# A decoder layer on one core: loads, tables and PSUM homes of the attention setup rearranged

## The chip, the cores and the metric

The kernel runs on one core of one Trainium2 chip. The metric is the device time of one execution in microseconds (us). Engines: TensorE (PE; PEld is its weight load), VectorE (DVE), ScalarE (ACT), GpSimd (POOL) and SyncE (SP), which issues DMAs. ScalarE and GpSimd issue DMAs too.

## The reference

A decoder layer on x of shape (16, 128, 256), in three parts, each with a residual and a layer norm:

```
importance = x @ Wi + bi                  # one number per token
mask       = the 32 most important of the 128 tokens of a batch
q = x @ Wq + bq;  k = (x @ Wk + bk) * mask;  v = (x @ Wv + bv) * mask
attn = softmax(q k^T / 4) over all 128 keys, 16 heads of 16
x = layernorm(x + (attn v) @ Wo + bo)
x = layernorm(x + long convolution of ctx, times x, per head)
x = layernorm(x + shared MLP + the two best of 16 expert MLPs)
```

Masked keys have score 0 and value 0, so only 32 keys per batch need scores; the other 96 add a known share to the softmax's denominator.

## The kernel before, in words

Each engine has its own program, written out by hand; semaphores order them. An engine works through its program in order, and so does each DMA queue's issuer. The change touches the setup ahead of the attention loop, the first 50 us.

**Loads.** SP (L434 to L439) issues `rowb` (three rows of 256, broadcast to 128 partitions: Wi, bo, bv), `colb` (bq, bk, bi as columns), the tables `cst` (identity, triangle, iota, head mask, ones), then x in four quarters `xall` of 512 KB, then `cstb` (bf16 tables for the expert ranking, used much later). It then waits for all four parts of xT (`x_in[1]` at 32) before it loads the rest of `cst` and the first context heads. ScalarE issues wq and xT[0], waits for quarter 0 of x, and issues xT[1], wk, wv, wo. xT[2] and xT[3] come into the same two buffers once queries(0) and queries(1) are done.

**VectorE** (from L896) zeroes `pick` and `vbd` (the block-diagonal value matrices, with a column of ones for the softmax's denominator), makes constants `half` and the scaled bias `bqs`, and signals `setup` three times. It makes 16 dot products of x with Wi, adds bi, and signals `imp_done`. After TensorE has turned the importances it finds the 32 largest (four rounds of max and match_replace), makes `chosenT`, and from its turned and counted form the selection matrices `pick`.

**TensorE** (from L535): `queries(g)` computes four batches' queries as two 128x512 results; each f32 matmul appears in the trace as two passes, so there are eight. Its order is: queries(0), turn importances, queries(1), turn and count the mask, 32 gather matmuls (L565) that pick the chosen tokens of x, eight transposes of the `picked` rows (L572), queries(2), keys (L582), values (L589, with the bias as a one-row matmul, L590), queries(3), and then the attention: scores(0), turn_scores(0), scores(1), weigh(0) and so on, and the loop `step(b)`, in which one turn has weigh, project, turn_x1, turn_scores, scores and turn_attn for different batches.

PSUM homes before: queries use the pairs `p_k8` (g even) and `p_t`/`p_x2` (g odd); gathered rows use `p_k8`; turned rows `p_y` and `p_o`; keys `p_t`/`p_x2`; values the pair `p_qs`, whose second bank `p_s` is also the home of scores and, earlier, of the turned mask. Since values fill `p_qs`, scores(0) must wait until they are placed in `vbd`, half by VectorE and half by ScalarE (`place_values`, L415).

**ScalarE** copies queries out of PSUM with bias and scale (`queries_all`, L1271), the second half of the gathered rows, the second half of the turned rows, the keys, its half of the values, and then queries(3). Only then does the attention start on it.

**GpSimd** zeroes `kerp`, prepares the convolution's kernel table in DRAM (`kerd`), loads gate and shared weights, adds bo to x (`residual`), makes block-diagonal keys (`blocks`, L1485), and after the third of these issues four large DMAs (L1526) that zero 9.2 MB in DRAM for the expert stage.

In the loop, ScalarE writes each batch's normed x1 (`x1_out`), SP stores it to DRAM (L445), and `x1_out(b)` waits for the store of b-2.

Of the kernel before, what the change touches and what calls it, by code (L numbers as in the profile page):

```python
# [9 lines left out]
ALU = mybir.AluOpType  # L10
ACT = mybir.ActivationFunctionType
# [51 lines left out]
def decoder_layer(nc, x, constb, xT, ctxd, ker, skip, Wq, Wk, Wv, Wo, cols, rows, consts, gate, w13, w2, sw13, sw2, out):  # L63
    with ExitStack() as ctx:
# [6 lines left out]
        def sem(name):  # L71
            return ctx.enter_context(nc.semaphore(name))
# [153 lines left out]
        p_s = p_qs[:, 1, :]  # L226
        p_valq = p_qs[:, :, :].rearrange("p a (c s) -> p (a c) s", c=C)
        p_t = ps("p_t", [P, GROUPS, S])
# [22 lines left out]
        p_ye = p_t[:, 0:2, :].rearrange("p g s -> p (g s)")  # L251
        p_qall = [[p_kv[:, :], p_8[:, :]], [p_t[:, :, :].rearrange("p g s -> p (g s)"), p_x2[:, :]]]
        p_picked = [p_kv[:, :].rearrange("p (q d) -> p q d", q=2), p_8[:, :].rearrange("p (q d) -> p q d", q=2)]
# [7 lines left out]
        xall_in = [sem(f"xall_in{q}") for q in range(4)]  # L261
        wq_in = sem("wq_in")
        cstb_in = sem("cstb_in")
        late_in = sem("late_in")
# [168 lines left out]
        def _(sp):  # L433
            sp.dma_start(rowb[:, :, :], rows.rearrange("(o a) d -> o a d", o=1).to_broadcast([P, 3, D])).then_inc(cst_in, 16)  # L434
            sp.dma_start(colb[:, :], cols).then_inc(cst_in, 16)
            sp.dma_start(cst[:, 0:C_PAIR], consts[:, 0:C_PAIR]).then_inc(cst_in, 16)
            for q in range(4):
                sp.dma_start(xall[:, q * 4:q * 4 + 4, :], x_v[:, q * 4:q * 4 + 4, :]).then_inc(xall_in[q], 16)
            sp.dma_start(cstb[:, :], constb).then_inc(cstb_in, 16)  # L439
            sp.wait_ge(x_in[1], 32)  # L440
# [95 lines left out]
        def _(pe):  # L536

            def queries(g):

                if g == 0:  # L540
                    pe.wait_ge(wq_in, 16)
                pe.wait_ge(x_in[g % 2], 16 + 16 * (g // 2))
                if g == 2:
                    pe.wait_ge(picked_out, 2)
                for m in range(C):
                    for c in range(C):
                        last = pe.matmul(p_qall[g % 2][m], wq[:, c, m * P:(m + 1) * P], xg[g % 2][:, c, :],
                                         start=(c == 0), stop=(c == C - 1))
                last.then_inc(qall_done, 1)
            pe.wait_ge(cst_in, 48)  # L550
            queries(0)
            pe.wait_ge(imp_done, 1)
            pe.transpose(p_y[0:B, 0:P], imp[:, :], ident).then_inc(impT_done, 1)
# [9 lines left out]
            for q in range(4):  # L563
# [3 lines left out]
                if q % 2 == 1:  # L567
                    last.then_inc(gathered, 1)
            pe.wait_ge(picked_out, 2)
            for c in range(C):  # L570
                for q in range(4):
                    last = pe.transpose(p_sel[c][:, q * P:(q + 1) * P], picked[:, q, c * P:(c + 1) * P], ident)  # L572
                last.then_inc(turned, 1)
            pe.wait_ge(w_in, 48)
            pe.wait_ge(cstb_in, 16)
            queries(2)
# [8 lines left out]

            for n in range(B // 4):
                o = p_val[n // 2][:, n % 2, :]
                for c in range(C):
                    pe.matmul(o, xsel[:, c, n * P:(n + 1) * P], wv[:, c, :], start=(c == 0), stop=False)  # L589
                last = pe.matmul(o, cst[0:1, C_ONES:C_ONES + P], rowb[0:1, 2, :], start=False, stop=True)  # L590
            last.then_inc(val_done, 1)
            pe.wait_ge(key_out, 1)
            queries(3)
            pe.wait_ge(val_out, 2)
            pe.wait_ge(qall_out, 4)

            def scores(b, j):

                pe.wait_ge(kbd_ready, b + 1)
                if not (known(b) and b < 1):  # L600
                    pe.wait_ge(shifted_ready, b)
                for c in range(C):
                    last = pe.matmul(p_s[:, c * 256:(c + 1) * 256], qall[:, c, b * S:(b + 1) * S], kbd[j][:, c, :, :],  # L603
                                     start=True, stop=True)
                last.then_inc(s_done, 1)
# [31 lines left out]
            def turn_x1(b, j):  # L637
# [5 lines left out]
                last.then_inc(x1T_done, 1)  # L643

            scores(0, 0)
            turn_scores(0, 0)
            scores(1, 1)
            weigh(0, 0)
            turn_scores(1, 1)
# [81 lines left out]

            pe.wait_ge(gate_in, 16)

            def rank_of(g):
# [152 lines left out]
        def _(v):  # L887
            done = [0]

            def chain(ins):  # L890

                ins.then_inc(dve, 1)
                done[0] += 1
                v.wait_ge(dve, done[0])

            v.memset(pick[:, :, :, :], 0.0)  # L896
            v.memset(vbd[:, :, :, :, :], 0.0).then_inc(setup, 1)
            v.wait_ge(setup, 1)
            for r in range(4):
                v.memset(vbd[32 * r:32 * r + 32, :, :, r, HD:HD + 1], 1.0)  # L900
            v.memset(half[:, 0:1], EPS)
# [3 lines left out]
            v.memset(half[:, 1:2], -0.5).then_inc(setup, 1)  # L905
            v.wait_ge(cst_in, 48)
            v.tensor_scalar(bqs[:, :], colb[:, 0:C], SCALE, None, ALU.mult).then_inc(setup, 1)
            for b in range(B):
                if b % 4 == 0:
                    v.wait_ge(xall_in[b // 4], 16)  # L910
                last = v.tensor_tensor_reduce(junk[:, b, :], xall[:, b, 0:D], rowb[:, 0, :], 1.0, 0.0, ALU.mult, ALU.add,
                                              imp[:, b:b + 1])
            chain(last)
            v.tensor_scalar(imp[:, :], imp[:, :], colb[:, 4:5], None, ALU.add).then_inc(imp_done, 1)
            v.wait_ge(impT_done, 1)
            chain(v.tensor_copy(impT[:, 0, :], p_y[0:B, 0:P]))
# [15 lines left out]
            v.wait_ge(gathered, 1)  # L932
            v.tensor_copy(picked[:, 0:2, :], p_picked[0]).then_inc(picked_out, 1)
            v.wait_ge(turned, 1)
# [319 lines left out]
        def _(a):  # L1254
# [5 lines left out]
            load_x(0)  # L1260
            a.wait_ge(xall_in[0], 16)
            load_x(1)
# [4 lines left out]
            def queries_all(g):  # L1267

                a.wait_ge(qall_done, g + 1)
                for c in range(C):  # L1270
                    last = a.activation(qall[:, c, g * 4 * S:(g + 1) * 4 * S], p_qall[g % 2][c], ACT.Identity,  # L1271
                                        bias=bqs[:, c:c + 1], scale=SCALE)
                last.then_inc(qall_out, 1)
# [12 lines left out]
            last.then_inc(key_out, 1)  # L1286
            a.wait_ge(val_done, 1)
            for n in (2, 3):
                for r in range(4):
                    last = place_values(a.copy, n, r)  # L1290
# [175 lines left out]
        def _(g):  # L1466

            g.memset(kerp[:, :], 0.0).then_inc(ker_zero, 1)
            g.wait_ge(ker_zero, 1)
            g.dma_start(kerp[:, D:2 * D], ker).then_inc(ker_in, 16)  # L1470
# [38 lines left out]
            for q in range(4):  # L1509
                g.wait_ge(xall_in[q], 16)  # L1510
            residual(0, 0)
            residual(1, 1)
# [212 lines left out]
```

## Time and profile before

| | us |
|---|---|
| median of 3 runs (410.41 to 411.38) | 411.34 |
| the profiled execution | 408.59 |
| its span in the trace | 406.8 |
| TensorE busy | 353.2 |
| VectorE / ScalarE / GpSimd busy | 222.0 / 176.2 / 219.4 |

The span is the time between the first and last recorded event of the profiled execution. An engine's busy share is a mean over the whole span; the slices and the chain of waits show where it is waited for. "PEclk" is the clock granted to TensorE as a share of full speed: 1.00 is 2.4 GHz and 0.50 is 1.2 GHz.

### The profile page before, as it was taken

The page shows a single profiled execution, that of the slowest core. Times are in us where ns is not written, and L with a number is a line of the kernel's source. Part 1 is how long each engine was busy: PE and PEld are TensorE (multiplying, and loading weights), DVE is VectorE, ACT ScalarE, POOL GpSimd, SP SyncE. Part 2 cuts the span into 40 slices and gives each one's busy share as a digit, 9 for nine tenths or more (in the row PEclk, how much of TensorE's full clock was granted, in tenths as well). Part 3 has the DMA queues.
Part 4 walks back from the last instruction along what each step waited for, and adds up shares of the span by engine and source line. Part 5 has one row for each costly group of instructions (what it writes and reads, how often), then busy time and mean ns, then how long its engine had stood idle before and what let it go on. Part 6 is the DMA issues. An engine that isn't in the chain of part 4 may idle for free.

```text
span 406.8 us, 7050 instructions
## 1 busy us (share of the span) xinstructions
PE 353.2 (87%) x2129; PEld 259.5 (64%) x2129; DVE 222.0 (55%) x627; ACT 176.2 (43%) x497; POOL 219.4 (54%) x353
## 2 busy tenths in 40 slices
PE   1779889899958999999998999996999999997670
PEld 0265479799736878888886777763667667664220
DVE  6810359878717777887765342222455555553181
ACT  0213425666632344334462222221667776775043
POOL 3200187667646667766626977760344544554282
PEclk9999989999989999999996999998999999998997
DMA  8940049931134344443241489647988999872693
GB/s 246 366 123 2 0 170 363 366 136 40 34 100 103 110 118 127 122 119 97 79 87 37 112 245 247 211 156 85 176 157 179 177 169 157 199 143 79 200 330 105
DMA packets 88763, 61.76 MB, mean 152 GB/s; under 512 B 60328, under 2 KB 82136, under 8 KB 88728
## 3 DMA queue, kind: packets, MB, share of 16 engines
q1 hardware_dynamic: 80328, 35.34, 37.7%
q0 software_dynamic: 6736, 22.84, 18.2%
q10 hardware_dynamic: 1664, 3.15, 2.1%
q8 instruction: 18, 0.29, 0.3%
q14 instruction: 17, 0.14, 0.1%
HBM read 22.48 MB, written 26.24 MB: 120 GB/s over the span
## 4 chain that ended last, share of the span: by engine, by line
PE 60%; POOL 16%; DMA 10%; issue 6%; DVE 3%; SPq 2%; ACT 2%; ACTq 0%; POOLq 0%
PE p_t L840 8%; POOL xsd L1644 7%; PE p_o L697 7%; PE p_qs L818 6%; PE p_k L818 6%; PE p_k L679 3%; DMA x1d<-x1r 3%; PE p_k L681 3%; PE p_k L680 3%; PE p_qs L603 3%; DMA xall<-in_x_dram 3%; PE p_qs L828 2%; PE p_qs L634 2%; PE p_k L565 2%; PE p_o L619 2%
## 5 line engine op out<-in xcount | busy, mean ns | idle before, releaser
L1651 POOL DMA_INDIRECT ypd<-room,idw x47 | 45.1, 960 | 58.5 <-ACT room L1438 57.9
L840 PE MATMUL p_t<-roomy 88*128 x282 | 39.0, 274 | 1.5 <-ACT room L1438 1.5
L1644 POOL DMA_INDIRECT xsd<-w13room,pos x32 | 31.0, 968 | 9.7 <-issue 8.5
L1485 POOL TENSOR_TENSOR kbd<-shared_room,cst 128x512 f32<-128x512 f32 x16 | 16.7, 1049 | 30.2 <-ACT shared_room L1285 20.9
L1542 POOL TENSOR_TENSOR room<-ctxr 128x768 f32<-128x768 f32 x16 | 27.3, 1704 | 7.7 <-PE p_k L681 7.7
L840 PEld LDWEIGHTS p_t<-roomy 88*128 88x128 bf16 x282 | 26.7, 97 | 5.8 <-issue 2.2
L727 PE MATMUL p_qs<-sw13s,xp 128*128 128x352 bf16 x96 | 30.1, 324 | 0.0
L727 PE MATMUL p_k<-sw13s,xp 128*128 128x352 bf16 x96 | 30.1, 324 | 0.0
L818 PE MATMUL p_k<-w13room,xp 128*128 x144 | 26.3, 320 | 3.7 <-DMA xp<-xsd 3.3
L818 PE MATMUL p_qs<-w13room,xp 128*128 x138 | 25.4, 321 | 1.6 <-DMA xp<-xsd 0.9
L801 PE MATMUL p_o<-sw2s,shT 128*128 128x256 f32 (+1 forms) x96 | 24.3, 390 | 0.6 <-ACT shT L1414 0.6
L1135 DVE TENSOR_TENSOR sh<-probs,p_qs 128x352 f32<-128x352 f32 x16 | 8.3, 521 | 29.3 <-ACT probs L1394 29.3
L1357 ACT COPY x2T<-p_x 128x256 f32<-128x256 f32 x16 | 5.9, 372 | 41.8 <-PE p_x L706 41.8
L1438 ACT ACTIVATE room<-p_t,idw 128x256 f32<-128x256 f32 x47 | 22.3, 474 | 2.8 <-PE p_t L840 2.7
L818 PEld LDWEIGHTS p_k<-w13room,xp 128*128 128x128 bf16 x144 | 12.8, 98 | 13.8 <-issue 8.6
L1200 DVE TENSOR_TENSOR room<-room,p_k 128x176 f32<-128x176 f32 x24 | 8.1, 338 | 24.5 <-ACT room L1422 24.5
L801 PEld LDWEIGHTS p_o<-sw2s,shT 128*128 128x128 f32 (+1 forms) x96 | 18.3, 198 | 3.6 <-ACT shT L1414 0.9
L1210 DVE TENSOR_TENSOR roomy<-roomy 88x256 bf16<-88x256 f32 x47 | 19.8, 421 | 1.2 <-ACT roomy L1430 1.2
L818 PEld LDWEIGHTS p_qs<-w13room,xp 128*128 128x128 bf16 x138 | 12.4, 99 | 12.1 <-issue 7.2
L1200 DVE TENSOR_TENSOR room<-room,p_qs 128x176 f32<-128x176 f32 x23 | 7.8, 337 | 21.6 <-ACT room L1422 21.6
L1206 DVE TENSOR_TENSOR roomy<-p_qs,roomy 88x256 f32<-88x256 f32 x47 | 19.4, 413 | 0.1
L619 PE MATMUL p_o<-shared_room,probs 128*128 128x68 f32 x128 | 17.1, 278 | 2.0 <-ACT probs L1304 2.0
(246 smaller groups left out, 906.2 us busy)
## 6 DMA issues: line engine op xcount, KB each, us to landing
xsd<-room POOLq DMA_DIRECT2D x3, 2352.0 KB, 15.7
w13room<-ypd SPq DMA_DIRECT2D x16, 256.0 KB, 5.9
ctxr<-in_ctx_dram SPq DMA_DIRECT2D x16, 192.0 KB, 3.1
w13room<-in_w_dram SPq DMA_DIRECT2D x16, 176.0 KB, 3.2
xsd<-room POOLq DMA_DIRECT2D x1, 2156.0 KB, 27.7
w13room<-in_xT_dram ACTq DMA_DIRECT2D x4, 512.0 KB, 5.6
xall<-in_x_dram SPq DMA_DIRECT2D x4, 512.0 KB, 9.4
toe<-kerd SPq DMA_DIRECT2D x16, 128.0 KB, 3.2
```

What stands on the lines that cost most here:

```text
L619: last = pe.matmul(o_v[:, g, :, :], probs[:, g, :], vbd[:, one(b), g, :, :].rearrange("p o r d -> p (o r) d"), start=True, stop=True)
L697: last = pe.matmul(p_back[:, c * P:(c + 1) * P], shares(prod[j], c, s), ident, start=(s == 0), stop=(s == DIAG + TURNS - 1), is_transpose= ...
L727: last = pe.matmul((p_a, p_b)[k], xp[j][:, q * C + c, :], sw13s[:, c, k * SI:(k + 1) * SI], start=(q == 0 and c == 0), stop=(q == 2 and c ...
L801: last = pe.matmul(p_z, shT[0:n, k, :], sw2s[0:n, k, :], start=(k == 0), stop=(k == 2))
L818: last = pe.matmul(p_ab[k % 2], xp[k][:, q * C + c, :], w13s[:, c, bass.ds(e, 1), :].rearrange("p o n -> p (o n)"), start=(q == 0 and c == ...
L840: last = pe.matmul(p_ye, hp[j][:, q, k, :], w2s[:, bass.ds(e, 1), k, :].rearrange("p o n -> p (o n)"), start=(q == 0 and k == 0), stop=(q ...
L1206: v.tensor_tensor(hrest[k % 2][:, :, :], p_hid, hp[k][:, 0, :, :], ALU.subtract).then_inc(hrest_ready, 1)
L1210: v.tensor_tensor(hp[k][:, 2, :, :], hrest[k % 2][:, :, :], hp[k][:, 1, :, :], ALU.subtract).then_inc(hparts_ready, 1)
L1438: a.activation(ys[k][:, :], p_ye, ACT.Copy, scale=idw[:, t, 1:2]).then_inc(ys_ready, 1)
L1542: last = g.tensor_tensor(part(o, 0, oc, (HB, 3), (1, HB)), part(k, 0, kc, (0, 3), (1, HB)), part(k, 0, kc, (B, 3), (1, HB)), ALU.mult)
L1644: g.indirect_dma_start(xsd, bass.IndirectOffsetOnAxis(pos[:, n:n + 1], 0), parts32[:, b, :], None).then_inc(scattered[k], 16)
L1651: g.indirect_dma_start(ypd, bass.IndirectOffsetOnAxis(idw[:, t, 0:1].bitcast(U32), 0), ys[k][:, :], None).then_inc(ys_stored[k], 16)
```

## The change

Loads on SP are put in another order: row 0 of `rowb` (Wi), the four quarters of x, `cst`, `colb`, rows 1:3 of `rowb`, `cstb`; ScalarE's xT[1] is issued after quarter 1 of x instead of quarter 0. Zeroing `vbd` and its ones go from VectorE to GpSimd, ahead of the kernel table's loads. `bqs` is made after the importances. Queries get PSUM homes of their own: queries(2) in `p_qs`, queries(3) in `p_y`/`p_o`; values move to `p_k8`. The transposes of picked rows start for quarters 0 and 1 while the second half is copied. The value bias is one 512-column matmul per pair of value blocks and comes first. scores(0) comes between values and queries(3), and turn_scores(0) and scores(1) ahead of the wait for the placed values. The wait for `cstb` moves to just before the expert ranking.

```diff
-        p_valq = p_qs[:, :, :].rearrange("p a (c s) -> p (a c) s", c=C)
+        p_valq = p_k8[:, :, :].rearrange("p a (c s) -> p (a c) s", c=C)
...
+                  [p_qs[:, 0, :], p_s], [p_y[:, :], p_o[:, :]]]
...
@@ sync
-            sp.dma_start(rowb[:, :, :], rows...[P, 3, D]).then_inc(cst_in, 16)
-            sp.dma_start(colb[:, :], cols).then_inc(cst_in, 16)
-            sp.dma_start(cst[:, 0:C_PAIR], consts[:, 0:C_PAIR]).then_inc(cst_in, 16)
+            sp.dma_start(rowb[:, 0:1, :], row(0, 1)).then_inc(wi_in, 16)
             for q in range(4):
                 sp.dma_start(xall[:, q * 4:q * 4 + 4, :], x_v[:, q * 4:q * 4 + 4, :]).then_inc(xall_in[q], 16)
+            sp.dma_start(cst[:, 0:C_PAIR], consts[:, 0:C_PAIR]).then_inc(cst_in, 16)
+            sp.dma_start(colb[:, :], cols).then_inc(cst_in, 16)
+            sp.dma_start(rowb[:, 1:3, :], row(1, 3)).then_inc(row_in, 16)
             sp.dma_start(cstb[:, :], constb).then_inc(cstb_in, 16)
@@ tensor
                 if g == 2:
-                    pe.wait_ge(picked_out, 2)
+                    pe.wait_ge(maskT_copied, 1)
+                if g == 3:
+                    pe.wait_ge(xsel_out, C)
...
-            pe.wait_ge(cst_in, 48)
             queries(0)
+            pe.wait_ge(cst_in, 32)
             pe.wait_ge(imp_done, 1)
...
-            pe.wait_ge(picked_out, 2)
+            pe.wait_ge(picked_half, 1)
+            for q in range(2):
+                for c in range(C):
+                    turn_picked(q, c)
+            pe.wait_ge(picked_out, 1)
             for c in range(C):
-                for q in range(4):
-                    last = pe.transpose(p_sel[c][:, q * P:(q + 1) * P], picked[:, q, c * P:(c + 1) * P], ident)
+                for q in range(2, 4):
+                    last = turn_picked(q, c)
                 last.then_inc(turned, 1)
...
-            for n in range(B // 4):
-                o = p_val[n // 2][:, n % 2, :]
-                for c in range(C):
-                    pe.matmul(o, xsel[:, c, n * P:(n + 1) * P], wv[:, c, :], start=(c == 0), stop=False)
-                last = pe.matmul(o, cst[0:1, C_ONES:C_ONES + P], rowb[0:1, 2, :], start=False, stop=True)
+            pe.wait_ge(row_in, 16)
+            for k in range(2):
+                pe.matmul(p_val[k], cst[0:1, C_ONES:C_ONES + P], rowb[0:1, 2:3, :].to_broadcast([1, 2, D]),
+                          start=True, stop=False)
+                for n in range(2 * k, 2 * k + 2):
+                    for c in range(C):
+                        last = pe.matmul(p_val[k][:, n % 2, :], xsel[:, c, n * P:(n + 1) * P], wv[:, c, :],
+                                         start=False, stop=(c == C - 1 and n % 2 == 1))
             last.then_inc(val_done, 1)
-            pe.wait_ge(key_out, 1)
-            queries(3)
-            pe.wait_ge(val_out, 2)
-            pe.wait_ge(qall_out, 4)
...
+            pe.wait_ge(qall_out, 3)
             scores(0, 0)
+            queries(3)
+            pe.wait_ge(key_out, 1)
             turn_scores(0, 0)
             scores(1, 1)
+            pe.wait_ge(val_out, 2)
+            pe.wait_ge(qall_out, 4)
             weigh(0, 0)
@@ vector
-            v.memset(vbd[:, :, :, :, :], 0.0).then_inc(setup, 1)
-            v.wait_ge(setup, 1)
-            for r in range(4):
-                v.memset(vbd[32 * r:32 * r + 32, :, :, r, HD:HD + 1], 1.0)
...
-            v.wait_ge(cst_in, 48)
-            v.tensor_scalar(bqs[:, :], colb[:, 0:C], SCALE, None, ALU.mult).then_inc(setup, 1)
+            v.wait_ge(wi_in, 16)
...
+            v.wait_ge(cst_in, 32)
             v.tensor_scalar(imp[:, :], imp[:, :], colb[:, 4:5], None, ALU.add).then_inc(imp_done, 1)
+            v.tensor_scalar(bqs[:, :], colb[:, 0:C], SCALE, None, ALU.mult).then_inc(setup, 1)
@@ scalar
-            a.wait_ge(xall_in[0], 16)
+            a.wait_ge(xall_in[1], 16)
             load_x(1)
...
             a.wait_ge(val_done, 1)
+            a.wait_ge(setup, 3)
@@ gpsimd
             g.memset(kerp[:, :], 0.0).then_inc(ker_zero, 1)
-            g.wait_ge(ker_zero, 1)
+            g.memset(vbd[:, :, :, :, :], 0.0).then_inc(ker_zero, 1)
+            g.wait_ge(ker_zero, 2)
+            for r in range(4):
+                last = g.memset(vbd[32 * r:32 * r + 32, :, :, r, HD:HD + 1], 1.0)
+            last.then_inc(setup, 1)
...
+            g.wait_ge(row_in, 16)
             residual(0, 0)
```

## Rows read from the trace of the kernel before

**Rows 1.** The page: TensorE's busy tenths in 40 slices.

```profile
PE   1779889899958999999998999996999999997670
```

**Rows 2.** Chain of waits, 0 to 70 us: start, length, what.

```profile
4.52 10.49 DMA xall<-in_x_dram
...
16.54 0.24 DVE imp L914
...
30.11 0.59 ACT room L1279
...
30.75 0.66 PE p_y L572 x4
31.41 0.44 PE p_o L572 x4
31.84 3.44 PE p_k L547 x8
...
39.58 0.62 PE p_qs L590 x2
40.20 1.06 PE p_qs L589 x4
...
48.89 1.40 issue
...
52.90 0.88 PE p_t L613 x4
53.77 1.72 PE p_qs L603 x4
...
58.73 0.84 PE p_o L619 x8
```

**Rows 3.** DMA queues, 0 to 5 us: packets, MB, share of 16 engines.

```profile
q1 hardware_dynamic: 186, 0.39, 48.1%
q10 hardware_dynamic: 166, 0.19, 12.3%
```

**Rows 4.** Timeline to 9 us: start, length, engine, line, shape [idle before].

```profile
3.84 3.69 DVE L897 MEMSET shared_room<- 128x4352 f32 x1 [0.85 <-issue]
...
8.95 5.31 PE L547 MATMUL p_k<-w13room,roomy 128*128 128x512 f32 x8 [8.95 <-DMA cst<-in_consts_dram]
```

**Rows 5.** SP's queue; then the landings of line 1258 (xT).

```profile
2.12 4.81 SPq L438 DMA_DIRECT2D xall<-in_x_dram  x4
...
DMA to landing us min/median/max: 3.3/5.6/7.0
```

**Rows 6.** Timeline from 40 to 58 us, VectorE, ScalarE and GpSimd.

```profile
40.09 2.05 POOL L1485 TENSOR_TENSOR kbd<-shared_room,cst 128x512 f32<-128x512 f32 x2 [20.87 <-ACT shared_room L1285]
...
45.29 3.06 ACT L415 COPY shared_room<-p_qs 32x256 f32<-32x256 f32 x8 [5.28 <-PE p_qs L590]
45.29 3.43 DVE L415 COPY shared_room<-p_qs 32x256 f32<-32x256 f32 x8 [13.16 <-PE p_qs L590]
...
52.46 1.41 POOL L1519 MEMSET room<- 128x1568 f32 x1
...
54.43 4.20 POOL L1526 DMA_DIRECT2D xsd<-room  x4 [0.30 <-POOL room L1522]
```

**Rows 7.** Windows: us, PE, PEld, DVE, ACT, POOL busy, PEclk, DMA share, GB/s.

```profile
11.00:12.00 1.00, 1.00 (x3) 0.48 (x2) 0.96 (x7) 0.00 (x0) 0.00 (x0) 1.00 1.10 347
...
49.00:53.00 4.00, 1.20 (x5) 0.78 (x6) 1.38 (x2) 1.50 (x3) 1.53 (x2) 1.00 0.00 0
...
53.50:54.00 0.50, 0.50 (x4) 0.41 (x3) 0.00 (x0) 0.19 (x1) 0.43 (x2) 0.50 0.00 0
...
72.00:82.00 10.00, 8.46 (x59) 7.37 (x58) 7.70 (x18) 6.28 (x17) 7.59 (x18) 1.00 1.01 366
82.00:106.00 24.00, 24.00 (x166) 21.87 (x165) 20.76 (x55) 15.25 (x41) 16.20 (x39) 1.00 0.20 70
```

**Rows 8.** Line 445, the stores of x1, 60 to 90 us.

```profile
DMA to landing us min/median/max: 1.7/6.3/7.7
```

More of the change, by code:

```diff
@@ L251, in decoder_layer @@
         p_ye = p_t[:, 0:2, :].rearrange("p g s -> p (g s)")
-        p_qall = [[p_kv[:, :], p_8[:, :]], [p_t[:, :, :].rearrange("p g s -> p (g s)"), p_x2[:, :]]]
+        p_qall = [[p_kv[:, :], p_8[:, :]], [p_t[:, :, :].rearrange("p g s -> p (g s)"), p_x2[:, :]],
+                  [p_qs[:, 0, :], p_s], [p_y[:, :], p_o[:, :]]]
         p_picked = [p_kv[:, :].rearrange("p (q d) -> p q d", q=2), p_8[:, :].rearrange("p (q d) -> p q d", q=2)]
@@ L262, in decoder_layer @@
         wq_in = sem("wq_in")
+        wi_in = sem("wi_in")
+        row_in = sem("row_in")
+        picked_half = sem("picked_half")
         cstb_in = sem("cstb_in")
@@ L433, in _, with row @@
         def _(sp):
-            sp.dma_start(rowb[:, :, :], rows.rearrange("(o a) d -> o a d", o=1).to_broadcast([P, 3, D])).then_inc(cst_in, 16)
-            sp.dma_start(colb[:, :], cols).then_inc(cst_in, 16)
-            sp.dma_start(cst[:, 0:C_PAIR], consts[:, 0:C_PAIR]).then_inc(cst_in, 16)
+            def row(lo, hi):
+                return rows[lo:hi, :].rearrange("(o a) d -> o a d", o=1).to_broadcast([P, hi - lo, D])
+            sp.dma_start(rowb[:, 0:1, :], row(0, 1)).then_inc(wi_in, 16)
             for q in range(4):
                 sp.dma_start(xall[:, q * 4:q * 4 + 4, :], x_v[:, q * 4:q * 4 + 4, :]).then_inc(xall_in[q], 16)
+            sp.dma_start(cst[:, 0:C_PAIR], consts[:, 0:C_PAIR]).then_inc(cst_in, 16)
+            sp.dma_start(colb[:, :], cols).then_inc(cst_in, 16)
+            sp.dma_start(rowb[:, 1:3, :], row(1, 3)).then_inc(row_in, 16)
             sp.dma_start(cstb[:, :], constb).then_inc(cstb_in, 16)
@@ L543, in queries @@
                 if g == 2:
-                    pe.wait_ge(picked_out, 2)
+                    pe.wait_ge(maskT_copied, 1)
+                if g == 3:
+                    pe.wait_ge(xsel_out, C)
                 for m in range(C):
                     for c in range(C):
-                        last = pe.matmul(p_qall[g % 2][m], wq[:, c, m * P:(m + 1) * P], xg[g % 2][:, c, :],
+                        last = pe.matmul(p_qall[g][m], wq[:, c, m * P:(m + 1) * P], xg[g % 2][:, c, :],
                                          start=(c == 0), stop=(c == C - 1))
                 last.then_inc(qall_done, 1)
-            pe.wait_ge(cst_in, 48)
             queries(0)
+            pe.wait_ge(cst_in, 32)
             pe.wait_ge(imp_done, 1)
@@ L568, in _, with turn_picked @@
                     last.then_inc(gathered, 1)
-            pe.wait_ge(picked_out, 2)
+            def turn_picked(q, c):
+                return pe.transpose(p_sel[c][:, q * P:(q + 1) * P], picked[:, q, c * P:(c + 1) * P], ident)
+            pe.wait_ge(picked_half, 1)
[3 more added lines that the diff above has]
+            pe.wait_ge(picked_out, 1)
             for c in range(C):
-                for q in range(4):
-                    last = pe.transpose(p_sel[c][:, q * P:(q + 1) * P], picked[:, q, c * P:(c + 1) * P], ident)
+                for q in range(2, 4):
+                    last = turn_picked(q, c)
                 last.then_inc(turned, 1)
             pe.wait_ge(w_in, 48)
-            pe.wait_ge(cstb_in, 16)
             queries(2)
@@ L732, in _ @@
             pe.wait_ge(gate_in, 16)
+            pe.wait_ge(cstb_in, 16)
             def rank_of(g):
@@ L932, in _ @@
             v.wait_ge(gathered, 1)
-            v.tensor_copy(picked[:, 0:2, :], p_picked[0]).then_inc(picked_out, 1)
+            v.tensor_copy(picked[:, 0:2, :], p_picked[0]).then_inc(picked_half, 1)
             v.wait_ge(turned, 1)
@@ L1270, in queries_all @@
                 for c in range(C):
-                    last = a.activation(qall[:, c, g * 4 * S:(g + 1) * 4 * S], p_qall[g % 2][c], ACT.Identity,
+                    last = a.activation(qall[:, c, g * 4 * S:(g + 1) * 4 * S], p_qall[g][c], ACT.Identity,
                                         bias=bqs[:, c:c + 1], scale=SCALE)
```

## The prediction

> **What bounds the kernel now.** I read the page's row of slices first: TensorE's digits in the first six slices (10.2 us each) are 1 7 7 9 8 8, and 9 or 8 nearly everywhere behind, so the head is the loosest stretch before the last slices [rows 1]. The profiled execution took 408.59 us, 1.8 us more than its span. All sums below are made against it; the median of the runs shown, 411.34, lies 2.75 us above it, and I carry the gain over to that median unchanged.
>
> Then the chain of waits from 0 to 60 us [rows 2], which is one serial thread. The last quarter of x lands at 15.01, its dot products end at 16.54 and the importances are ready at 16.78. They are turned on TensorE, queries(1) follows, the chosen mask is turned, `pick` is built, 32 matmuls gather. Then come, from 30.11, the copy of the second half (0.59), eight transposes (0.66 + 0.44), queries(2), keys, values (38.71 to 45.26), queries(3) (45.26 to 48.89), an idle 1.40, the first scores, VectorE's maximum and shift, the first turned scores at 52.90 and, from 58.73, a chain that is nearly all TensorE. What this last point gains, the end gains: from 82 to 106 us TensorE is busy for 24.00 of 24.00 [rows 7], so the loop cannot absorb an earlier start in slack of its own.
>
> **Part A, loads and importances.** The chain now waits for x, and x waits behind the tables on SP's queue. In the first 5 us SP's queue q1 takes 48.1% of the 16 engines' time for only 0.39 MB, while q10 takes 12.3% for 0.19 MB [rows 3]: the broadcast rows cost 0.481 x 5 = 2.4 us of all engines, 0.16 MB per us, where later windows move 347 to 366 GB/s [rows 7]. Row 0 alone is a third of it, 0.8 us. Ahead of x's last quarter there go then: start at 1.7, 0.8 for row 0, and 2.10 MB of x with 0.26 of wq and 0.52 of xT[0] at 0.36 MB per us (from those windows), 8.0 us; that is 10.5 if xT[1] is served wholly behind it. xT[1] is issued after quarter 1 instead of 0; wholly ahead it adds 0.52/0.36 = 1.5, and wk at most 0.7. I take 12.1, where 15.0 was. Four reductions and their reads follow (1.5, from 15.01 to 16.54 [rows 2]), so 13.6. The addition of colb's bias now also needs `cst` and `colb`, 0.26 MB behind x: 0.7 us alone, 1.4 shared with ScalarE's weights, so 12.8 to 13.5, just under cover; with 0.24 for the addition and a margin of 0.1 for that tie the turn starts at 14.0 instead of 16.8: **2.8 us**. Bounds: 4.5 (xT[1] behind, tables at once) and 0.8. The low end is from SP's queue: its four x issues took 4.81 us [rows 5], so the queue fills, and tables behind x can be late by two microseconds more than I count.
>
> The Trainium skill ("DMA: Bandwidth & Descriptors", section "Queues, rings and completion order") says that an engine goes round its queues packet by packet. By it xT[1], in packets twice as long as x's, would take two thirds of the rate beside x, and the quarter would land near 12.4 and the gain would be 2.5; no row here shows the two alone.
>
> What hides beside part A: queries(0) needs wq and xT[0] only, not the tables (it started at 8.95 on `cst`, and took 5.31 [rows 4] where eight such passes take 3.44 [rows 2]: it begins at the low clock). xT[0] had landed at most 7.0 us after its issue at 1.25 [rows 5], so even from 8.25 it ends at 13.6, before 14.0. The zeroing of `vbd` leaves VectorE (3.69 us, with 0.73 for the ones [rows 4]) and costs GpSimd, by its own memset of 1568 elements in 1.41 [rows 6], 3.9 us for 4352, and 5.7 if VectorE's memset of 1.76 shuts it out; with the ones it is done by 8, and the gather needs it at 20. Behind it on GpSimd stand ker's and skip's loads, kerd's store and gate, some 4 to 6 us later; their reader on SP stands behind a wait for xT[3], which is issued only after queries(1), and the path needs the convolution's tables behind the whole loop. bqs moves behind the importances, so ScalarE's queries_all(0) starts near 14.3, as now (8.95 + 5.31 [rows 4]), and ends within 3 us; the gather asks for it at 20. xT[1] must land before 14.3 for queries(1); by the sum above it does at 12 to 13.
>
> **Part B, turning the gathered rows.** Four of eight transposes slip under ScalarE's 0.59 copy: 1.10 after the copy becomes some 0.55. **0.5 us**; bounds 0.3 and 0.65. The wait for `cstb` goes too, worth nothing: queries(2) follows the last transpose at once [rows 2].
>
> **Part C, values.** Now 38.71 to 45.26, 6.54 us: 16 passes and 8 passes of the one-row bias. A pair of bias passes shows 0.62 where 2 x 256 columns take 0.43 (a 512-column pass is 3.44/8 = 0.43), and the four passes after it 1.06 instead of 0.86 [rows 2]: about 0.2 for each change of height. After: four bias passes of 512 columns, 1.72, 16 passes, 3.44, and four changes, 0.8: 5.96. **0.6 us**; bounds 1.4 (changes free) and 0.2 (a bias pass keeps its 0.31 per 256 columns; I see nothing that makes it dearer, so not below nothing). The rows 1:3 of rowb stand behind `cst` but 20 us ahead of this use.
>
> **Part D, order after the values.** Call the end of the values V. Before: queries(3) to V+3.63, idle, scores(0) at V+5.03, turned scores at V+7.64, weigh(1) at V+13.47. The idle 1.40 is ScalarE, which placed values (3.06) and then copied queries(3) out before scores(0) was let go [rows 2, 6].
> After: scores(0) V to V+0.9 (kbd(0) is ready at 41.1 [rows 6], and ScalarE copies queries(2) out ahead of the keys that kbd is made of); queries(3) to V+4.35. VectorE places values to V+3.46 (3.43 [rows 6]), then maximum and shift at 0.7 each: turned scores start at V+4.96, **2.7 us** earlier. scores(1) to V+6.3. ScalarE: placing to V+3.1, queries(3) out V+4.4 to V+5.7, zero share, exponentials to V+6.6. weigh(0) to V+7.5, turn(1) at V+7.8 (VectorE), scores(2) and turn_attn to V+9.4: weigh(1) at V+9.4, in all **4.1 us**. The other 1.4 is the clock: from 53.5 to 54 the granted clock is 0.50, 1.2 GHz [rows 7], behind a stretch (49 to 53) in which TensorE worked 1.20 of 4 us; turned scores took 0.88 and scores(1) 1.72 [rows 2], twice their time at 2.4 GHz. In the new order TensorE is busy for 8 of those 9.4 us with no gap above 0.6, and I expect no fall. GpSimd: blocks(2) at V+1.1, memset 1.41, four issues 4.20 [rows 6], so blocks(3) ends at V+9.3; scores(3) asks at V+11.6. Bounds: 4.4, and 2.3 with the clock falling all the same.
>
> The Trainium skill ("TensorE: Matmul & The Clock Gate", section "HAM oscillation — how this bites in real kernels") says that gaps spent waiting drop the array to its low clock, so the next burst starts cold. It agrees with the fall at 53 and would speak against the gap that remains between queries(0) and the turn of the importances; there the trace shows a gap of 2.5 us, from 14.26 to 16.8, without a fall behind it, and by it the sum stays.
>
> **Sum.** 2.8 + 0.5 + 0.6 + 4.1 = 8.0 us: 400.6 against 408.59, and 403.3 as a median. Its own range is 401.5 to 405.3.
>
> **Rivals.**
> 1. The tables take x's place (0.15): `cst`, `colb` and the ring behind four x issues land near 16.5, so part A is nothing. For it: SP's queue is seen full [rows 5]. Against: total bytes ahead are fewer. Gain 5.2, 406.1.
> 2. The clock falls in another place (0.12): 1.2 GHz for one stretch like that of now, at the same price, 1.4: gain 6.6, 404.7. For it: TensorE still stops at the importances and at VectorE's shift.
> 3. Loads do better (0.13): the upper bound of part A, 1.7 more, gain 9.7, 401.6.
> 4. The shift is lost before the end (0.05): part of the loop or a late load goes by something that doesn't move; within 0.3% of 411.34, so 410.1 to 412.6. Against it: the 24.00 of 24.00.
> 5. Slower (0.06), by x1's stores. The zeroing fills the DMA engines until 82 (share 1.01 before, 0.20 behind), and a store then lands after 6.3 us in the median and up to 7.7 [rows 8]; x1_out(b) waits for the store of b-2, two turns of 3.5 us back, and TensorE lost 1.54 of the 10 us from 72 to 82 [rows 7, 8]. The change starts the zeroing 5 us earlier against the values (V+4.1 for V+9.2). If each of five stores landed 2 us later than now, ScalarE would hold every turn by that, 10 us: 413.3. It decides from landings of about 9 us. Against it: against weigh(1) it starts only 1.0 us earlier (5.3 ahead for 4.3), and ends so much earlier too; I count it at nothing, plus or minus 0.5.
>
> **Chances.** Forecast 0.49. A measurement of this kernel tells 0.3% (1.2 us) from no change. Faster: forecast and rivals 1 to 3, 0.89; same 0.05, slower 0.06. Range for 8 in 10: 400.3 (forecast bounds with rival 3, sums of 11) to 408.0 (rival 1 with low ends of B to D, 3.3).
>
> **What would show it.** The turn of the importances near 14.0; setup done by 8 on GpSimd; values in 6.0 us; TensorE's turned scores 5 us after the values; granted clock 1.00 through that stretch; weigh(1) at 50.8 instead of 58.7; the rest of the chain the same, moved. Wrong if `cst` or `colb` is what the importances wait for by over 0.5 us, if queries(1) waits for xT[1], or if stalls on x1's stores between 60 and 75 exceed 1.5 us.

## The result and the profile after

The changed kernel takes 405.51 us (median of 4 runs, 404.78 to 406.98), the kernel before beside it 410.88. The ratio is 0.9884 (95% interval 0.9844 to 0.9924), some 4.8 us; the medians differ by 5.4. A second series gave 404.88 against 410.77, 0.9877 (0.9826 to 0.9929). The forecast was 403.3, faster by 8.0: right in sign, and three fifths of that gain came.

The profiled execution of the changed kernel (406.98, span 405.1) was the slowest of its four, and the one of before (408.59) lies under all four runs beside it (409.74 to 411.38), so these two profiles show a smaller gain, 1.7 us of span, than the medians do. The chain of waits (start, length, what) answers to [rows 2]. The gather of 32 passes stood in the kernel before as

```profile
22.93 7.16 PE p_k L565 x32
```

and now the chain is

```profile
1.65 9.92 DMA xall<-in_x_dram
11.59 5.85 DMA w13room<-in_xT_dram
...
17.49 1.98 PE p_t L556 x4
...
23.12 8.85 PE p_k L574 x32
31.99 0.59 ACT room L1295
...
32.62 0.44 PE p_y L579 x2
33.06 0.22 PE p_o L579 x2
33.28 3.44 PE p_qs L556 x8
...
40.15 1.05 PE p_k L602 x2
41.20 1.93 PE p_k L606 x8
43.12 1.05 PE p_k L602 x2
44.17 1.94 PE p_k L606 x8
...
51.15 0.63 PE p_t L626 x4
51.78 0.88 PE p_qs L616 x4
...
55.90 0.84 PE p_o L632 x8
```

The reader is to see four things. The head now waits for quarter 1 of x and behind it for xT[1], which lands at 17.44. The gather takes 8.85, not 7.16. The stretch behind ScalarE's copy is 0.66 (was 1.10), the values 5.96 (was 6.54), and turned scores start 5.04 after the values. weigh(1) stands at 55.90 where it stood at 58.73.

Its timeline at the start (start, length, engine, line, shape, idle before): GpSimd's zeroing is done at 5.9, and the turn of the importances, at 16.39, is 0.4 earlier than before and not 2.8. The dot products of L925 wait once, until quarter 0 has landed at 10.16, and from there they follow each other to 16.01. The last four begin at 14.50, just as quarter 3 lands (some 10.9 us after its issue at 3.6).

```profile
1.18 3.72 POOL L1486 MEMSET shared_room<- 128x4352 f32 x1
...
4.96 0.92 POOL L1489 MEMSET shared_room<- 32x64 f32 x4
...
10.16 0.43 DVE L925 CUSTOM_DVE_ANT_0 w13room<-xall,rowb 128x256 f32<-128x256 f32 x1 [7.13 <-DMA xall<-in_x_dram]
...
16.01 0.23 DVE L929 TENSOR_SCALAR imp<-imp,colb 128x16 f32<-128x16 f32 x1
...
16.39 0.27 PE L562 MATMUL p_y<-cst,imp 128*16 128x128 f32 x1 [1.22 <-DVE imp L929]
...
17.49 1.98 PE L556 MATMUL p_t<-w13room,roomy 128*128 128x512 f32 x4 [0.83 <-DMA w13room<-in_xT_dram]
```

Windows of the same kernel (us, busy of each engine, then PEclk, DMA share, GB/s): the first four show DMA engines that are busy for 0.23 to 0.88 of the time and move 45 to 313 GB/s, the fifth shows the clock at 1.2 GHz in the gather.

```profile
2.00:3.00 1.00, 0.00 (x0) 0.00 (x0) 1.00 (x6) 0.00 (x0) 1.00 (x1) 1.00 0.23 45
3.00:4.00 1.00, 0.00 (x0) 0.00 (x0) 0.03 (x4) 0.00 (x0) 1.00 (x1) 1.00 0.50 140
4.00:5.00 1.00, 0.00 (x0) 0.00 (x0) 0.00 (x0) 0.00 (x0) 0.94 (x2) 1.00 0.66 219
5.00:6.00 1.00, 0.00 (x0) 0.00 (x0) 0.00 (x0) 0.00 (x0) 0.89 (x5) 1.00 0.88 313
...
24.00:26.00 2.00, 2.00 (x6) 1.60 (x5) 0.00 (x0) 0.00 (x0) 0.00 (x0) 0.50 0.09 21
```

### The profile page after: what moved, and what is told of

It is laid out like the page before. It is cut to its first block, busy times and chain, and to the rows that moved or that the text cites. A ratio compares the mean times of both kernels' runs of the same rounds, so it can differ in the third digit from the quotient of the medians.

```text
span 405.1 us, 7049 instructions
## 1 busy us (share of the span) xinstructions
PE 354.5 (87%) x2125; PEld 259.7 (64%) x2125; DVE 217.8 (54%) x622; ACT 175.9 (43%) x497; POOL 224.0 (55%) x358
## 3 DMA queue, kind: packets, MB, share of 16 engines
q0 software_dynamic: 6736, 22.84, 16.3%
## 4 chain that ended last, share of the span: by engine, by line
PE 59%; POOL 15%; DMA 12%; issue 6%; DVE 4%; ACT 2%; SPq 1%; ACTq 0%; POOLq 0%
POOL xsd L1666 7%; PE p_t L859 7%; PE p_o L715 7%; PE p_k L837 6%; PE p_qs L837 6%; PE p_k L697 3%; DMA x1d<-x1r 3%; DMA xp<-xsd 3%; PE p_k L698 3%; PE p_k L699 3%; DMA xall<-in_x_dram 2%; PE p_qs L847 2%; PE p_k L574 2%; PE p_qs L616 2%; PE p_qs L647 2%
## 6 DMA issues: line engine op xcount, KB each, us to landing
xsd<-room POOLq DMA_DIRECT2D x3, 2352.0 KB, 15.2
```

## Experiments

Medians beside those of before in the same series: first four 410.77, next four 410.81, next three 410.62, last 411.28. "Turn" is the start of the importances' turn on TensorE, "gather" the start and length of the 32 passes.

| run | turn | gather | median, or the one run |
|---|---|---|---|
| before | 16.82 | 22.93, 7.14 | 410.8 |
| changed, first profile | 16.39 | 23.12, 8.83 | 405.51 |
| after_again | 16.41 | 23.14, 7.14 | 404.88 |
| loads_back | 17.09 | 22.75, 8.83 | 405.44 |
| order_only | 16.90 | 23.00, 8.83 | 406.41 |
| xt1_q0 | 17.69 | 23.35, 8.83 | 405.28 |
| fill_gap | 16.79 | 23.61, 7.07 | 405.02 |
| x_before_row | 14.78 | 21.37, 7.14 | 402.80, one run |
| x_alone | 20.74 | 26.41, 7.14 | 407.56, one run |
| combined | 16.81 | 22.60, 7.07 | 404.62 |
| x_first | 15.06 | 21.40, 7.14 | 402.98 |
| x_first_xt1 | 18.19 | 25.52, 8.83 | 408.11 |
| row_distinct | 13.86 | 20.31, 8.83 | 404.65, one run |
| wi_copies | 14.11 | 20.72, 8.83 | 403.08 |

**after_again**, the changed kernel unaltered.

> The changed kernel once more, for the gather. In its first profile the 32 gather passes took 8.85 us, 1.7 more than before, with the granted clock at 0.50 for about 3.4 us. Theory 1 (the fall is a matter of where this execution stood): the gather takes 7.2 in this profile and the span is near 403. Theory 2 (the new order of loads makes the gap that lets the clock fall each time): it takes 8.8 again and the span is near 405.

Theory 1 held: the gather took 7.14 and the span is 402.7, 4.1 under before's. The fall in the gather comes and goes between profiles: it stands in 7 of the 12 that have no filling passes, order_only with the loads of before among them. So it is no work of the new order of loads, and it costs 1.7 us.

**loads_back**

```diff
-            sp.dma_start(rowb[:, 0:1, :], row(0, 1)).then_inc(wi_in, 16)
+            sp.dma_start(rowb[:, :, :], row(0, 3)).then_inc(wi_in, 16)
+            sp.dma_start(colb[:, :], cols).then_inc(cst_in, 16)
+            sp.dma_start(cst[:, 0:C_PAIR], consts[:, 0:C_PAIR]).then_inc(cst_in, 16)
             for q in range(4):
                 sp.dma_start(xall[:, q * 4:q * 4 + 4, :], x_v[:, q * 4:q * 4 + 4, :]).then_inc(xall_in[q], 16)
-            sp.dma_start(cst[:, 0:C_PAIR], consts[:, 0:C_PAIR]).then_inc(cst_in, 16)
-            sp.dma_start(colb[:, :], cols).then_inc(cst_in, 16)
-            sp.dma_start(rowb[:, 1:3, :], row(1, 3)).then_inc(row_in, 16)
...
-            a.wait_ge(xall_in[1], 16)
+            a.wait_ge(xall_in[0], 16)
```

> The changed kernel with the old order of loads (rowb whole, colb, cst, then x; xT[1] behind quarter 0); everything else as changed. Theory of the moment: the new order of loads gained nothing on the path (the importances are turned only 0.4 us earlier and queries(1) waits for xT[1] until 17.5), so this is as fast as the changed kernel or 0.2 us faster: turn of the importances at 16.8, gather from 22.9, median within 1 us of the changed kernel's, 4.8 to 5.5 under before. Rival, the forecast's part A: the loads are worth 2.8 us and this is that much slower than the changed kernel.

405.44 against 404.88: the old order costs nothing that can be told apart, and its gather even starts 0.4 earlier. The forecast's part A, 2.8 us, is refuted as a gain of this kernel.

**order_only**, the kernel before with the new homes (`p_valq` in `p_k8`, two more pairs in `p_qall`) and this order:

```diff
+            pe.wait_ge(qall_out, 3)
             scores(0, 0)
+            queries(3)
+            pe.wait_ge(key_out, 1)
             turn_scores(0, 0)
             scores(1, 1)
+            pe.wait_ge(val_out, 2)
+            pe.wait_ge(qall_out, 4)
             weigh(0, 0)
```

> The kernel before with part D alone: PSUM homes of queries and values, scores(0) ahead of queries(3), turned scores and scores(1) ahead of the wait for the values. Theory: this is most of the gain, 3.7 to 4.1 us (turned scores at V+5.0, weigh(1) at V+9.8, clock 1.00 there), so 406.8 to 407.2 against 410.9. Rival: the gain is given back in the loop at the stores of x1, and it is under 2 us.

406.41, 4.4 under before; 0.9898 (0.9849 to 0.9946). In its chain the values end at V = 47.02 and weigh(1) starts 9.79 later, the same 9.79 as in the changed kernel (V = 46.11; V is the end of the values, as in the prediction):

```profile
46.39 0.64 PE p_k L593 x2
...
56.81 0.84 PE p_o L618 x8
```

Part D is by itself the greater part of the gain.

**xt1_q0**, only `a.wait_ge(xall_in[0], 16)` ahead of xT[1].

> The changed kernel with xT[1] issued behind quarter 0 of x instead of quarter 1. Theory: queries(1) no longer waits for xT[1]; mask turned 0.8 us earlier (20.4), and the median 0.5 to 0.8 us lower. Rival: xT[1] takes the rate from quarters 2 and 3, which land 0.7 us later or more, the importances with them, and nothing is gained.

405.28, no gain, as the rival had it. queries(1) waits no more. The dot products end at 16.46, half a microsecond later, and the importances then wait for colb behind x, which neither theory named:

```profile
17.31 0.23 DVE L929 TENSOR_SCALAR imp<-imp,colb 128x16 f32<-128x16 f32 x1 [0.85 <-DMA colb<-in_cols_dram]
```

**fill_gap**

```diff
+            pe.wait_ge(qall_out, 1)
+            for n in range(3):
+                pe.matmul(p_picked[0][:, 0, :], ident, xall[:, n, 0:D], start=True, stop=True)
             pe.wait_ge(pick_done, 1)
-            pe.wait_ge(qall_out, 1)
```

> The changed kernel with six needless passes (three products of the identity with x, into the bank that the gather then overwrites) between counting the mask and the gather. Theory (the clock falls in the gather because TensorE is little used between 15 and 23 us, and whether it does depends on where the execution stands): the gather takes 7.2 in the profile, the slow runs of 407 go, and the median is up to 0.5 us lower. Rival: the passes wait for queries_all(0) or delay the gather by 0.3 us or more and the fall comes all the same, so the median is the same or 0.5 higher.

The gather runs in 7.07, here and in the other filled kernel, but starts at 23.61 (0.4 of it because x came later in this execution), and the median of 405.02 is no better.

Two profiles without a fall don't prove that the filling prevents it, since five of twelve unfilled ones show none either.

**x_before_row**

```diff
-            sp.dma_start(rowb[:, 0:1, :], row(0, 1)).then_inc(wi_in, 16)
             for q in range(4):
                 sp.dma_start(xall[:, q * 4:q * 4 + 4, :], x_v[:, q * 4:q * 4 + 4, :]).then_inc(xall_in[q], 16)
+                if q == 0:
+                    sp.dma_start(rowb[:, 0:1, :], row(0, 1)).then_inc(wi_in, 16)
```

> The changed kernel with row 0 of rowb issued behind quarter 0 of x. Theory (the slow first 5 us are a start-up that bytes taken away do not shorten): quarter 0 still lands at 9.7 to 10.1, the importances at 15.8 to 16.0. Rival, as the forecast had it (the broadcast row costs 0.8 us of the engines, and x behind it waits that long): quarter 0 at 9.3, importances at 15.2.

The start-up theory fell: the importances came at 14.39, 1.6 earlier than in the changed kernel. The rival, which had the forecast's 0.8 us for the row, was too small as well: it had them at 15.2.

**x_alone**, `a.wait_ge(xall_in[0], 16)` ahead of wq and xT[0].

> The changed kernel with wq and xT[0] held back until quarter 0 of x has landed, so that x's queue has the engines to itself. This is no better kernel, since queries(0) comes late. Start-up theory: the first 5 us still move under 0.4 MB, with the DMA share far under 1, and quarter 0 lands at 8 to 8.5, not before; full rate only from about 6. Rival (the two queues share and the start is slow because of the sharing): quarter 0 lands by 6.5, the share is near 1 from 3 us on.

Quarter 0 landed at 7.2 with the row still ahead of it, between the two theories' numbers; 2 to 5 us moved 75, 144 and 236 GB/s. ScalarE's queue is not what makes the start slow. It doesn't tell the row from a start-up. The first of these windows does speak against one more rival, that few of the 16 engines serve a broadcast: with SP's queue alone they are busy for 0.63 of the time (ten engines' worth) and move 75 GB/s.

```profile
2.00:3.00 1.00, 0.00 (x0) 0.00 (x0) 1.00 (x6) 0.00 (x0) 1.00 (x1) 1.00 0.63 75
```

**combined**: fill_gap, xt1_q0, and colb issued ahead of x.

> The changed kernel with xT[1] behind quarter 0, colb ahead of x (in the run with xT[1] alone the importances waited 0.85 us for colb) and the six filling passes. Theory: no wait for colb or xT[1], the importances at 16.0 to 16.6 and queries(1) at once behind them, gather from 22.6 in 7.2 us: median 0.5 to 1.2 us under the changed kernel's 404.9. Rival (xT[1] takes its bytes from the quarters of x): importances at 17, and no gain.

404.62, 0.3 under the changed kernel's 404.88 in another series, which can't be told from nothing. The profile has the theory's times (importances at 16.43, gather from 22.60 in 7.07), but the 0.5 to 1.2 us that it promised for the median did not come. The importances waited 0.38 for `cst`, which landed at 16.3 where it had landed at 13.3.

**x_first**, x_before_row timed.

> The changed kernel with row 0 of rowb behind quarter 0 of x, timed. Its one look gave 402.8, the importances at 14.4 instead of 16.0. Theory (the broadcast row holds up what stands behind it by some 1.6 us): median 403.0 to 403.6, 1.5 under the changed kernel's 404.9, importances at 14.4 again. Rival (the one look was a lucky start): importances at 15.5 to 16, median 404.5 to 405.

402.98; ratio to before 0.9837 (0.9786 to 0.9888), importances at 14.49, the theory's numbers. The turn follows only at 15.06, when queries(0) has ended, so less hides beside the loads than before. Windows of it: x runs at 233 and 375 GB/s, and then, when the broadcast row's turn has come, the rate falls to 65 with the engines at 0.24.

```profile
2.00:3.00 1.00, 0.00 (x0) 0.00 (x0) 1.00 (x6) 0.00 (x0) 1.00 (x1) 1.00 0.90 233
3.00:4.00 1.00, 0.00 (x0) 0.00 (x0) 0.03 (x4) 0.00 (x0) 1.00 (x1) 1.00 1.08 375
4.00:5.00 1.00, 0.00 (x0) 0.00 (x0) 0.00 (x0) 0.00 (x0) 0.94 (x2) 1.00 0.64 217
5.00:6.00 1.00, 0.00 (x0) 0.00 (x0) 0.00 (x0) 0.00 (x0) 0.89 (x5) 1.00 0.24 65
```

The hole follows the row. It takes ScalarE's queue (q10) with it: between 5 and 6 us that queue moves 0.01 MB (packets, MB, share of 16 engines), though xT[0], issued on it near 1.3, lands only at 8.5.

```profile
q1 hardware_dynamic: 57, 0.06, 20.9%
q10 hardware_dynamic: 2, 0.01, 3.5%
```

**x_first_xt1**, both.

> The same, with xT[1] issued behind quarter 0 (landed near 5) instead of quarter 1. Theory: queries(1) no longer waits (it waited from 15.05 to 15.74), but xT[1] now shares the rate with x's last quarters, as in the run with xT[1] alone: importances 0.5 to 1 us later, so the median is within 0.5 us of the other. Rival: 0.7 lower.

Neither: 408.11, 5 us slower than x_first. xT[1], issued near 5, goes ahead of x's later quarters; VectorE waits 2.10 and 1.23 us for quarters 2 and 3, and queries(1) and the gather run partly at 1.2 GHz. Of the 5.9 us between the two spans 3.1 stand at the turn (18.19 for 15.06), 1.0 more at the end of queries(1) and 1.7 in the gather.

```profile
13.60 0.42 DVE L926 CUSTOM_DVE_ANT_0 w13room<-xall,rowb 128x256 f32<-128x256 f32 x1 [2.10 <-DMA xall<-in_x_dram]
16.30 0.42 DVE L926 CUSTOM_DVE_ANT_0 w13room<-xall,rowb 128x256 f32<-128x256 f32 x1 [1.23 <-DMA xall<-in_x_dram]
...
17.81 0.23 DVE L930 TENSOR_SCALAR imp<-imp,colb 128x16 f32<-128x16 f32 x1
```

The edit moves more than xT[1]. ScalarE issues wk, wv and wo straight behind it, and these 0.79 MB come 4.8 us earlier too. The first two lines are their start in x_first and here; the last two are the two queues from 12 to 13 us here.

```profile
10.21 0.46 ACTq L1281 DMA_DIRECT2D roomy<-in_Wk_dram  x1
5.43 0.69 ACTq L1281 DMA_DIRECT2D roomy<-in_Wk_dram  x1
...
q1 hardware_dynamic: 202, 0.19, 54.6%
q10 hardware_dynamic: 202, 0.19, 54.4%
```

So x's last quarters ran at half the rate beside the weights. What xT[1] alone would cost was not tried.

**row_distinct**

```diff
-            sp.dma_start(rowb[:, 0:1, :], row(0, 1)).then_inc(wi_in, 16)
+            sp.dma_start(rowb[:, 0, :], consts[:, 0:D]).then_inc(wi_in, 16)
```

> The changed kernel, order as changed, but what is loaded ahead of x is not row 0 of `rows` broadcast to 128 partitions: it is 128 different rows of the table (same bytes, same 1 KB pieces), so the importances are those of other weights. Theory (the row is slow because 128 pieces read the same address): from 2 to 4 us the engines move over 200 GB/s, quarter 0 lands by 8 and the importances come at 14.4 or before. Rival (whatever stands first pays a start-up): 2 to 4 us stay under 150 GB/s and the importances come at 16.0.

The theory held. Same bytes, same place, 128 different addresses: the row lands 2.5 us after its issue, not 5.3, the engines move 251 GB/s from 2 us on, quarter 0 is there by 7.4, and the importances come at 13.34:

```profile
2.00:3.00 1.00, 0.00 (x0) 0.00 (x0) 1.00 (x6) 0.00 (x0) 1.00 (x1) 1.00 0.89 251
3.00:4.00 1.00, 0.00 (x0) 0.00 (x0) 0.03 (x4) 0.00 (x0) 1.00 (x1) 1.00 1.00 346
...
13.34 0.38 DVE L929 TENSOR_SCALAR imp<-imp,colb 128x16 f32<-128x16 f32 x1
```

This load from issue to landing (last number, us) in the kernel before with three rows, in the changed one, and here:

```profile
rowb<-in_rows_dram SPq DMA_DIRECT2D x1, 384.0 KB, 4.6
rowb<-in_rows_dram SPq DMA_DIRECT2D x1, 128.0 KB, 5.3
rowb<-in_consts_dram SPq DMA_DIRECT2D x1, 128.0 KB, 2.5
```

**wi_copies**, Wi as 128 copies in DRAM (a new input `wic`, laid out on the host as bi is already):

```diff
-            sp.dma_start(rowb[:, 0:1, :], row(0, 1)).then_inc(wi_in, 16)
+            sp.dma_start(rowb[:, 0, :], wic).then_inc(wi_in, 16)
```

> The changed kernel with Wi laid down in DRAM as 128 copies and loaded as 128 different rows ahead of x, so that nothing ahead of x reads one address 128 times; the computation is whole. Theory (as in the run with distinct rows: full rate from 2 us, importances at 13.3, gather from 20.3): gather at 20.3 where the changed kernel has 23.1 and the kernel with the row behind quarter 0 has 21.4; median 402.0 to 402.6. Rival (what is gained ahead of the gather is lost to the clock in it or to the stores of x1): median 403 or more.

The importances came at 13.73 and the gather at 20.72, each 0.4 later than the theory had it (2 to 3 us moved 123 GB/s, not 251), and the median is 403.08, the rival's side of 403 by a hair, its runs between 401.20 and 406.75; ratio to before 0.9806 (0.9757 to 0.9855). This profile fell to the low clock in the gather (8.83). It and x_first are the best kernels of the study, both some 2 us under the changed kernel by their medians, and not to be told apart; the intervals of their ratios overlap the changed kernel's, so the gain rests as much on the earlier importances as on the times.

## Why the prediction was right in sign and too large

**The base and the bottleneck.** Right for the head, one serial thread. The reason given for the loop was wrong: from 82 us on it is all TensorE, but ahead of that, from 67 to 81, the chain goes through two stores of x1. What is gained at weigh(1) stays all the same, since these stores move with it: before has 46.93 us from weigh(1) to the loop's last maximum (58.73 to 105.66), after_again 47.33 (54.23 to 101.56); their spans differ by 4.1, and weigh(1) by 4.50.

**Part A.** It stood in the prediction as "Row 0 alone is a third of it, 0.8 us" and gave 2.8 us. Measured: the turn came 0.4 earlier, then queries(1) waited for xT[1] until 17.49, and the gather began 0.2 us later than before: part A is -0.2. The loads alone are worse than that: the mask is turned 0.63 later (21.12 for 20.49), and 0.43 comes back behind it, where VectorE waits shorter for the counted mask. That is so in every profile without filling passes except those of before and order_only, and nothing here explains it. First line before, second changed:

```profile
21.93 0.17 DVE L925 TENSOR_TENSOR place<-chosen,p_o 128x16 f32<-128x16 f32 x1 [1.00 <-PE p_o L558]
22.12 0.17 DVE L941 TENSOR_TENSOR place<-chosen,p_o 128x16 f32<-128x16 f32 x1 [0.56 <-PE p_o L567]
```

The step that failed is the size of the row's term: the broadcast's cost was taken in proportion to its bytes. The rows [rows 3] gave only a share of time for a mixture, and the third was a guess about what they count. One row is read 128 times like three, and it took 5.3 us to land where three took 4.6. The engines reach their full rate only at 5 us in the kernel before and at 6 in the changed one, whose total by then is no larger. With distinct addresses in its place the importances come at 13.34 and the turn at 13.86, where the prediction had 14.0; x's quarters and the tables were sound to some 0.3 us. How the cost grows with the number of reads was not tried.

The sum also let only four reductions follow the last quarter. VectorE needs some 5.9 us for all sixteen once quarter 0 is there, so a late quarter 0 by itself, at 10.16, puts the importances at 16.0.

**The bound on xT[1].** The prediction asked whether queries(1) would wait for it, and named that as a way to be wrong; it waited 0.83. The sum had it land at 12 to 13; it landed at 17.44, because quarter 1, behind which it is issued, landed only at 11.57. The row is not all of it: in row_distinct queries(1) still waited 0.56, until 14.68. Issuing it earlier together with the weights isn't the cure (xt1_q0, x_first_xt1), since they take their rate from x or from the tables.
**The tables, rival 1.** They were not waited for in the changed kernel: `cst` landed at 13.3 and colb at 15.4, while the dot products ended at 15.97. But colb was two microseconds later than the sum had it, and only the late dot products covered it.

**Zeroing on GpSimd, bqs, cover.** Right: 3.72 against 3.9 forecast, 0.92 for the ones, done at 5.9, VectorE's memset still 1.76 beside it. Nothing waited.

**Part B.** 0.5 forecast, 0.44 measured (1.10 to 0.66). **Part C.** 0.6 forecast, 0.58 measured: 5.96 to the hundredth, the 0.2 for each change of height included.

**Part D.** 4.1 forecast, 3.7 measured (V+13.47 to V+9.79), in the changed kernel and in order_only. The turned scores came at V+5.04 for V+4.96; the rest is in the second turn: turn(1) at V+8.05 for 7.8 and weigh(1) 0.15 later still. The granted clock stayed 1.00 there in the changed kernel, as forecast.

**Given back at the stores.** I counted this at nothing, plus or minus 0.5. From weigh(1) on, 30 us hold 28.46 us of TensorE work in the kernel before and 27.98 in the changed one, so 0.48 more is lost. The chain puts it at the stores of x1, which ScalarE waits for: the second of them on the path takes 5.90 where it took 5.22 (5.82 in after_again). Before, then changed:

```profile
67.00 5.90 DMA x1d<-x1r
75.33 5.22 DMA x1d<-x1r
...
64.16 5.94 DMA x1d<-x1r
72.30 5.90 DMA x1d<-x1r
```

The last two of the changed kernel's three windows are

```profile
65.90:75.90 10.00, 9.30 (x65) 8.30 (x64) 8.27 (x22) 5.85 (x15) 7.42 (x17) 1.00 1.02 368
75.90:85.90 10.00, 8.68 (x60) 7.68 (x58) 7.42 (x21) 5.83 (x15) 6.07 (x15) 1.00 0.44 160
```

Rival 5's mechanism is real, at a twentieth of the price it needed: the longest landing is 7.9 us (7.7 before), not 9. Why that store takes longer, though the zeroing ends earlier, stays open.

**The clock, rival 2.** It said that the low clock would come in another place. It does come in the gather, but there by execution, with the new loads and with those of before (order_only, whose program up to the gather is that of the kernel before). The kernel before's one profile had none, and the prediction took from it that the gap ahead of the importances costs nothing. So it is no cost of the change, but part of the spread of the runs; that it is also part of why that profile lay 2.3 us under its median is likely and not shown. With it the first profile of the changed kernel shows a gain of 2.83 at weigh(1), and without it after_again shows 4.50.

**The sum.** -0.2 + 0.44 + 0.58 + 3.7 = 4.5 at weigh(1), less 0.4 at the stores: 4.1, which is the difference of the two spans without a fall in the gather (406.8 and 402.7). The ratios give 4.8 and 5.0, whose intervals hold it. The medians' 5.4 to 5.9 lie above it; that difference I can't account for from profiles.

**The range.** 405.51 lies within 400.3 to 408.0, but for no reason that the prediction gave. Parts B to D came nearly as forecast, and part A's loss of 3.0 us found room in the range because rival 1 had part A at nothing, by tables that turned out not to be waited for. Its own narrower range, 401.5 to 405.3, is missed by 0.2. The upper end was also mis-added: the low ends of B to D are 0.3, 0.2 and 2.3, which is 2.8 and not 3.3, and gives 408.5.

## What to carry to other kernels

Don't price a broadcast load by its bytes: one row to 128 partitions took as long here as three. Put nothing of the kind ahead of the data that the first engine waits for, or lay the copies out in DRAM. An accumulator's home in PSUM can set the order of work: a second home let the scores go ahead of a copy, and that was worth more than all else here. Forecast from more than one profile, or from one checked against its median: whether a stretch ran at the low clock in it is worth 1.7 us here.

## What the runs showed of the hardware

- 128 reads of 1 KB from one address hold up both queues: 45 and 140 GB/s from 2 to 4 us (changed kernel), against 251 and 346 for 128 different rows in the same place, and 65 at a DMA share of 0.24 where they stand behind a quarter of x (x_first, 5 to 6 us). That is 2.7 us of the importances' time (16.01 and 13.34), or 2.3 with the copies of Wi (13.73).
- Four transfers on another queue, 1.3 MB issued from 5 us on instead of from near 9.8, made the kernel 5 us slower (x_first_xt1, 408.11, against x_first, 402.98); beside the weights x had half the engines' packets, 202 of 404.
- The same code at the same time of its execution ran 32 passes in 7.14 or in 8.83 us (changed kernel, two profiles, from 23.14 and 23.12): at 2.4 GHz throughout, or with a stretch at 1.2 GHz.
